# Layer norm 1 folded behind its projection, named ScalarE table sets, and a reordered transition between two stages

**Profiler page.** How to read it: one execution, slowest core, us unless ns; L and a number is a source line. 1 busy time by engine, 2 the same in 40 slices (tenths; PEclk the granted TensorE clock), 3 DMA queues, 4 the chain that set the end, 5 groups by cost and what they waited for, 6 DMA issues and landing times.

```text
span 1100.4 us, 25695 instructions
## 1 busy us (share of the span) xinstructions
PE 888.6 (81%) x5423; PEld 783.4 (71%) x5424; DVE 611.6 (56%) x2002; ACT 621.2 (56%) x1475; POOL 546.2 (50%) x445
## 2 busy tenths in 40 slices
PE   2667788877787786631299999999999999899994
PEld 2566677766676675531288888888888888688884
DVE  3367777775777667520145555555555555355552
ACT  3468888887788876300145555555555554355552
POOL 2204444554355446450055666566666664463774
PEclk9878888888788888875699999999999999899998
DMA  7834444544354433358756666677666668865863
GB/s 252 292 143 176 176 174 165 190 176 172 140 187 171 166 144 111 115 161 273 249 103 106 106 105 107 107 163 162 106 108 106 107 104 202 247 114 138 124 108 44
DMA packets 90816, 167.78 MB, mean 152 GB/s; under 512 B 11921, under 2 KB 76049, under 8 KB 86673
## 3 DMA queue, kind: packets, MB, share of 16 engines
q0 software_dynamic: 41728, 63.04, 30.3%
q1 hardware_dynamic: 47888, 103.10, 28.7%
q10 hardware_dynamic: 1152, 1.12, 0.4%
HBM read 76.66 MB, written 90.55 MB: 152 GB/s over the span
## 4 chain that ended last, share of the span: by engine, by line
PE 49%; DMA 19%; ACT 12%; issue 8%; DVE 8%; SPq 2%; POOLq 1%; POOL 0%; ACTq 0%; DVEq 0%
PE bank L1189 13%; PE bank L1191 13%; PE bank L1190 13%; DMA out<-ysb,dest 8%; DMA ring<-split_w 6%; DMA X<-in_x 4%; PE bank L1243 3%; PE bank L1273 3%; ACT ring L630 2%; DVE shl L968 2%; ACT ring L622 2%; ACT ring L592 1%; ACT L597 1%; ACT L610 1%; DMA xl<-lists 1%
## 5 line engine op out<-in xcount | busy, mean ns | idle before, releaser
L562 POOL DMA_INDIRECT out<-ysb,dest x208 | 324.7, 1561 | 282.1 <-ACT ysb L727 145.5
L528 POOL DMA_INDIRECT lists<-ring,pos x192 | 185.6, 967 | 216.6 <-DVE pos L949 157.6
L1060 DVE TENSOR_TENSOR xTl<-bank,xTh 128x256 fp32r<-128x256 f32 x208 | 88.4, 425 | 226.9 <-ACT xTh L711 209.1
L716 ACT ACTIVATE hTh<-bank 128x256 fp32r<-128x256 f32 x208 | 80.1, 385 | 203.2 <-PE bank L1273 201.4
L1189 PE MATMUL bank<-ring,xTh 128*128 x416 | 184.7, 444 | 2.3 <-issue 1.5
L1190 PE MATMUL bank<-ring,xTh 128*128 x416 | 165.6, 398 | 0.0
L1191 PE MATMUL bank<-ring,xTl 128*128 x416 | 165.6, 398 | 0.0
L711 ACT ACTIVATE xTh<-bank 128x256 fp32r<-128x256 f32 x208 | 80.2, 385 | 127.6 <-PE bank L1243 127.2
L1189 PE MATMUL bank<-ring,hTh 128*128 x416 | 134.7, 324 | 0.3 <-DVE hTl L1066 0.3
L1243 PE MATMUL bank<-cs,xl 128*128 128x128 f32 x416 | 80.4, 276 | 62.5 <-DMA xl<-lists 62.5
L1066 DVE TENSOR_TENSOR hTl<-bank,hTh 128x256 fp32r<-128x256 f32 x208 | 88.4, 425 | 76.2 <-ACT hTh L716 75.7
(11 more groups left out here) (153 smaller groups left out, 1921.5 us busy)
## 6 DMA issues: line engine op xcount, KB each, us to landing
xl<-lists SPq DMA_DIRECT2D x208, 136.5 KB, 2.1
split_w<-ring SPq DMA_DIRECT2D x16, 1536.0 KB, 5.0
ring<-split_w SPq DMA_DIRECT2D x16, 1536.0 KB, 6.6
ring<-in_weights SPq DMA_DIRECT2D x17, 768.0 KB, 5.5
X<-in_x POOLq DMA_DIRECT2D x16, 512.0 KB, 4.7
out<-X SPq DMA_DIRECT2D x16, 512.0 KB, 3.4
out<-ysb,dest POOLq DMA_INDIRECT x208, 3.9
lists<-ring,pos POOLq DMA_INDIRECT x192, 2.7
```

Source lines behind the costliest of these rows:

```text
L528: nc.gpsimd.indirect_dma_start(out=lists, out_offset=bass.IndirectOffsetOnAxis(ap=pos[p][:, i:i + 1], axis=0), in_=x2[p][:, j, :], in_offs ...
L562: nc.gpsimd.indirect_dma_start(out=rows, out_offset=bass.IndirectOffsetOnAxis(ap=dest[u][:, 0:1], axis=0), in_=ysb[u][:], in_offset=None, ...
L716: nc.scalar.activation(hTh[:, u % 2].rearrange("p k t -> p (k t)"), p_hT[u % 2][:, 0:FF], ACT.Copy).then_inc(s_hh, 1)
L1060: nc.vector.tensor_tensor(xTl[:, u % 2].rearrange("p k t -> p (k t)"), p_xT[u % 2][:, 0:D], xTh[:, u % 2].rearrange("p k t -> p (k t)").bi ...
```

**Timings so far.**

| | before |
|---|---|
| median of 3 runs | 1100.44 us |
| the profiled execution's own time | 1102.28 us |
| its span in the profile | 1100.4 us |
| PE, share of the span busy | 81% |
| VectorE (DVE) | 56% |
| ScalarE (ACT) | 56% |
| GpSimd (POOL) | 50% |
| mean granted TensorE clock | 0.902 |

**Computes.**

```python
def layernorm(x):                     # over the 256 features, no weights
    m = mean(x); v = var(x)
    return (x - m) / sqrt(v + 1e-5)

def gnn(X, A, W, a):                  # W is 256 x 128, a is 2 x 128 x 1
    h = X @ W
    e = leaky_relu(h @ a[0] + (h @ a[1]).T, 0.2) + -1e9 * (1 - A)
    return concat([softmax(e) @ h, h])

def ffn(x):                           # 16 experts, top 3 of 16 for each token
    shared = swiglu(x @ shared_gate_up.T) @ shared_down.T
    affinity = sigmoid(x @ gate_w.T)
    sel = top_k(affinity + expert_bias, 3)
    gating = affinity[sel] / (affinity[sel].sum() + 1e-9)
    return shared + sum(gating * (swiglu(x @ expert_gate_up[sel].T) @ expert_down[sel].T))

x = x + gnn(layernorm(x), adj, W, a)
x = x + ffn(layernorm(x))
```

**Patch.** Layer norm 1 is no longer applied to `x`. The mean over the features is taken out of `W` once at the start, by subtracting from each column its mean; a second copy of each group of `x` is loaded by SyncE and transposed as it is; and the factor 1/deviation is applied as the scale of the copy of `h` out of PSUM. The table sets of ScalarE are named around the SiLU. In the transition, the lists are padded as soon as the counts are there, the first two experts' weights are loaded before that, and the weights of experts 3 to 6 are loaded between the tiles of the second stage.

```diff
+LOADED = 2 * (RING - 4)
-        ln1 = sb("ln1", [P, 2, GS, 2], F32)
+        ln1 = sb("ln1", [P, 2, GS], F32)
-        xn1 = in_slot(0, 0, 2 * GS, D).rearrange("p (i j) d -> p i j d", i=2)
+        xin = in_slot(0, 0, 2 * GS, D).rearrange("p (i j) d -> p i j d", i=2)
...
 # SyncE
+            def load_again(c, p, r):
+                wait(sp, s_t1, c - 1)
+                sp.dma_start(xin[:, p], xg[bass.ds(c + 0, 1)].squeeze(0)).then_inc(s_xin[p], 16)
-            stages(sp, (3, expert_weights), (-1, store_group))
+            stages(sp, (4, load_again), (3, expert_weights), (-1, store_group))
             sp.wait_ge(s_wout[0], 16 * (E // 2))
             sp.wait_ge(s_wout[1], 16 * (E // 2))
-            sp.wait_ge(s_rows, 1)
-            for e in range(0, E, 2):
-                pad_list(sp, e, s_pad[0])
             for e in range(2):
                 wait(sp, s_w, 16 * e)
                 sp.dma_start(ring[:, e].bitcast(F32), split_w[e]).then_inc(s_w, 16)
+            sp.wait_ge(s_counted, 1)
+            for e in range(0, E, 2):
+                pad_list(sp, e, s_pad[0])
             stages(sp, (-1, store_group), groups=late_groups)
-            sp.wait_ge(s_w, 16 * 2)
-            sp.dma_start(ring[:, 2].bitcast(F32), split_w[2]).then_inc(s_w, 16)
+            sp.wait_ge(s_rows, 1)
...
             for m in range(AHEAD):
                 load_tile(m, m)
-            for e in range(3, RING):
-                sp.wait_ge(s_w, 16 * e)
-                sp.dma_start(ring[:, e].bitcast(F32), split_w[e]).then_inc(s_w, 16)
+            sp.wait_ge(s_w, 16 * 2)
+            sp.dma_start(ring[:, 2].bitcast(F32), split_w[2]).then_inc(s_w, 16)
             def step_b(j, u, r):
                 if listed(j, AHEAD):
                     load_tile(j + AHEAD, (u + AHEAD) % 8)
-                if listed(j, -4) and not (isinstance(j, int) and j == 4):
-                    next_expert(j - 4)
+                if isinstance(j, int) and j % 2 == 0 and j < LOADED:
+                    e = 3 + j // 2
+                    sp.wait_ge(s_w, 16 * e)
+                    sp.dma_start(ring[:, e].bitcast(F32), split_w[e]).then_inc(s_w, 16)
+                if listed(j, -LOADED):
+                    next_expert(j - LOADED)
...
 # ScalarE
-            def norm1(c, p, r):
-                act.wait_ge(s_ln1[6], c + 1)
-                wait(act, s_t1, c - 1)
-                for j in range(GS):
-                    last = nc.scalar.activation(xn1[:, p, j], X1[...], ACT.Identity, bias=..., scale=...)
-                last.then_inc(s_xn1, 1)
             def copy_h(c, p, r):
-                for i in range(2):
-                    last = nc.scalar.activation(hsb[:, p, 2 * i:2 * i + 2], p_h[i][...], ACT.Copy)
+                act.wait_ge(s_ln1[5], c + 1)
+                for j in range(GS):
+                    at0 = (j % 2) * (O + 2)
+                    last = nc.scalar.activation(hsb[:, p, j], p_h[j // 2][:, at0:at0 + O + 2], ACT.Copy,
+                                                scale=ln1[:, p, j:j + 1])
             def shared_silu(s, p, r):
+                nc.scalar.preload_act_table_set("silu_and_others")
                 for f in range(KF):
                     ...
+                nc.scalar.preload_act_table_set("natural_log_exp_and_others")
-            stages(act, (0, copy_x2T), (-1, shared_silu), (3, norm1), (0, exp_logits), ...
+            stages(act, (0, copy_x2T), (-1, shared_silu), (0, exp_logits), ...
-            stages(act, (-1, shared_silu), (-1, high0), (-1, high1), groups=late_groups)
-            act.wait_ge(s_rows, 1)
+            act.wait_ge(s_counted, 1)
             for e in range(1, E, 2):
                 pad_list(act, e, s_pad[1])
+            stages(act, (-1, shared_silu), (-1, high0), (-1, high1), groups=late_groups)
...
 # VectorE, at the start; newton1(3), the shift of layer norm 1, is gone from its stages
+            nc.vector.memset(mean_of, 1.0 / D).then_inc(s_prep, 1)
+            dve.wait_ge(s_mean, 1)
+            nc.vector.tensor_tensor(wext[:], wext[:], p_h[1][:, 0:O + 2].unsqueeze(1).to_broadcast([P, KD, O + 2]),
+                                    ALU.subtract).then_inc(s_prep, 1)
-            nc.vector.tensor_copy(counts_i[:], cnt[0:1, :])
+            nc.vector.tensor_copy(counts_i[:], cnt[0:1, :]).then_inc(s_counted, 1)
...
 # TensorE
+            for k in range(KD):
+                last = nc.tensor.matmul(p_h[1][:, 0:O + 2], mean_of, wext[:, k], start=(k == 0), stop=(k == KD - 1))
+            last.then_inc(s_mean, 1)
-            def transpose_xn1(c, p, r):
-                pe.wait_ge(s_xn1, c + 1)
+            def transpose_x(c, p, r):
+                pe.wait_ge(s_xin[p], 16 * r + 16)
                 ...
-                        last = nc.tensor.transpose(p_t[k][...], xn1[:, p, j, k * P:(k + 1) * P], ident)
+                        last = nc.tensor.transpose(p_t[k][...], xin[:, p, j, k * P:(k + 1) * P], ident)
```

More of the change, by code:

```diff
@@ L193, in build @@
         hsb = in_slot(2, WX, 2 * GS, O + 2).rearrange("p (i j) d -> p i j d", i=2)
+        mean_of = in_slot(2, WX + 2 * GS * (O + 2), P)
         x2 = [in_slot(3, i * GS * ROW, GS, ROW) for i in range(2)]
@@ L253, in build @@
         s_x = [sem(f"x_loaded{i}") for i in range(2)]
+        s_xin = [sem(f"x_again{i}") for i in range(2)]
         s_wa = sem("wa_product")
@@ L259, in build @@
         s_wout = [sem(f"weights_out{i}") for i in range(2)]
-        s_ln1 = [sem(f"ln1_step{i}") for i in range(7)]
+        s_ln1 = [sem(f"ln1_step{i}") for i in range(6)]
         s_ex1 = [sem(f"guess1_step{i}") for i in range(2)]
         s_ex2 = [sem(f"guess2_step{i}") for i in range(2)]
-        s_xn1 = sem("xn1_ready")
-        s_t1 = sem("xn1_transposed")
+        s_mean = sem("column_means")
+        s_t1 = sem("x_transposed")
         s_xnT = sem("xnT_ready")
@@ L287, in build @@
         s_tb = sem("table_steps")
+        s_counted = sem("counts_ready")
         s_rows = sem("table_rows")
@@ L413, in _ @@
                 sp.dma_start(dst, src).then_inc(s_const, 16)
+            sp.wait_ge(s_const, 16 * CONSTS)
+            sp.dma_start(lists[E * REGION:E * REGION + P, :], pad).then_inc(s_pad_spare, 16)
             def load_weights(m):
@@ L438, in store_group @@
                     s_store[0 if early else 1], 16)
-            stages(sp, (3, expert_weights), (-1, store_group))
+            def load_again(c, p, r):
+                wait(sp, s_t1, c - 1)
+                sp.dma_start(xin[:, p], xg[bass.ds(c + 0, 1)].squeeze(0)).then_inc(s_xin[p], 16)
+            stages(sp, (4, load_again), (3, expert_weights), (-1, store_group))
             sp.wait_ge(s_wout[0], 16 * (E // 2))
             sp.wait_ge(s_wout[1], 16 * (E // 2))
-            sp.wait_ge(s_const, 16 * CONSTS)
-            sp.dma_start(lists[E * REGION:E * REGION + P, :], pad).then_inc(s_pad_spare, 16)
-            sp.wait_ge(s_rows, 1)
-            for e in range(0, E, 2):
-                pad_list(sp, e, s_pad[0])
             for e in range(2):
@@ L500, in step_b @@
                     load_tile(j + AHEAD, (u + AHEAD) % 8)
-                if listed(j, -4) and not (isinstance(j, int) and j == 4):
-                    next_expert(j - 4)
+                if isinstance(j, int) and j % 2 == 0 and j < LOADED:
[4 more added lines that the diff above has]
+                    next_expert(j - LOADED)
             each_tile(sp, step_b)
+            for m in range(SLOTS + DRAIN - LOADED, SLOTS):
+                next_expert(m)
             for i in range(BUFS):
@@ L624, in exp_scores @@
                 last.then_inc(s_exp, 1)
-            def norm1(c, p, r):
-                act.wait_ge(s_ln1[6], c + 1)
-                wait(act, s_t1, c - 1)
-                for j in range(GS):
-                    last = nc.scalar.activation(xn1[:, p, j], X1[:, bass.ds(4 * c + j, 1)].squeeze(1), ACT.Identity,
-                                                bias=ln1[:, p, j, 1:2], scale=ln1[:, p, j, 0:1])
-                last.then_inc(s_xn1, 1)
             def copy_probT(b, p, r):
@@ L649, in copy_h @@
                 wait(act, s_xh1, c - 1)
-                for i in range(2):
-                    last = nc.scalar.activation(hsb[:, p, 2 * i:2 * i + 2],
-                                                p_h[i][:, 0:2 * (O + 2)].rearrange("p (j n) -> p j n", j=2), ACT.Copy)
+                act.wait_ge(s_ln1[5], c + 1)
[3 more added lines that the diff above has]
+                                                scale=ln1[:, p, j:j + 1])
                 last.then_inc(s_hsb, 1)
@@ L698, in _ @@
             high0, high1 = gated_high(0), gated_high(1)
-            stages(act, (0, copy_x2T), (-1, shared_silu), (3, norm1), (0, exp_logits), (2, exp_scores), (3, copy_xnT),
+            stages(act, (0, copy_x2T), (-1, shared_silu), (0, exp_logits), (2, exp_scores), (3, copy_xnT),
                    (1, guess2), (3, split_next), (-1, high0), (2, copy_probT), (-1, high1), (4, guess1), (3, copy_h),
```

(24 more changed lines are left out.)

**Estimate beforehand.** The prediction took the first stage as bounded by a chain through in-order engines, ScalarE its fullest link, and the second stage by TensorE. 1100 - 40 (first stage) - 38 (transition) = 1022 us, range 998 to 1050.

**After the run.** Change in run time: -7.7%.

The changed kernel takes 1017.09 us, the median of four runs (1013.95 to 1018.83), against 1101.68 us for the kernel before on the same chip: a ratio of 0.9234, with a 95% interval from 0.9189 to 0.9279. That is 84 us less (79 to 89), and the forecast was 78.

A forecast was written before the change was run, and what follows sets the result against it.

The forecast's parts named there:

- 40 us for the first stage: First stage: 2.7 us saved for each of 15 groups, 40 us in all.
- 38 us for the transition: Transition: work starts near 490 us of the old scale, less a few us of delays; 38 us saved.
- the four loads go: ScalarE, per group: if the named set serves logarithm and exponential, four table loads of 1.283 us go, 5.1 us.
- the load behind the SiLU: ScalarE: this table load stays, in place of the one ahead of the logits' exponential.
- the 2.7 us per group: First stage: of some 4.6 us on the chain of waits, 2.7 us counted for each of 15 groups.
- the normalisation's 2.07 us: ScalarE, per group: normalising four tiles takes about 2.07 us, counted as lying on the chain of waits.
- the 4.6 us on the chain: First stage, per group: normalisation and the second guess's two table loads, some 4.6 us of ScalarE's 6.6 us loss.
- The second load of x: First stage: 8 MB more on a DMA system that is 45% busy, given no cost.
- an allowance of a few us: Transition: a few us lost when weights and tiles share the queue and ScalarE pads ahead of the last shared group.
- a second stage that stays bound by TensorE: Second stage: itself stays bound by TensorE, with no saving in the sum.

**Why the time fell, and where the prediction's terms were off.**

The total was forecast as 1022 us and is 1017.09 us. That it came so near is partly luck: it is the sum of a term that was too small, 40 us for the first stage (60 us with its start), and one that was too large, 38 us for the transition (21 us).

**The main cause is two lines.** The named table sets, put alone into the kernel before, took it from 1102.01 to 1033.13 us (ratio 0.9396, interval 0.9358 to 0.9434): by that ratio 67 of the 84 us. Each of the two layer norms starts from a guess of 1/deviation, a logarithm and an exponential on ScalarE. Before the change, each of these four had a table load of 1.283 us ahead of it, in every step (one turn of the first stage's pipeline); with the set named they have none. The prediction read this rightly: the four loads go, and the load behind the SiLU takes the place of the one ahead of the logits. The Trainium skill, ScalarE: Activation LUTs, "Table sets: the hidden batching unit", says that a logarithm and then an exponential need one load, since one set holds both. The trace of before disagrees for loads that were put in automatically, with 22 loads at each of the two in 11 groups; it holds once the set is named.

**The step that failed is the 2.7 us per group, 40 us in all, counted for the first stage.** The 15 steps are 65.9 us shorter, 4.4 us each. Nearly all of it lies in eleven full steps: such a step went from 26.6 to 20.5 us, some 6.1 us, and the other four (the first, the ninth and the last two) together hardly changed. With only the named sets added, the 6.1 us can be followed within one step. The chain up to the shared expert's down product (TensorE's last large product in a step) is 4.1 us shorter, and from there to the next step 2.0 us are saved. The prediction had nothing like the second part, TensorE's clock. Before, TensorE waits 3.35 us for the transposed probabilities of the attention (3.4 us in all eleven full steps), works 1.16 us and waits again, 2.34 us in the step followed and 0.9 to 2.4 us in the others; behind that the granted clock is 0.50, which is 1.2 GHz, and the down product's matmuls start every 0.21 us. With both waits at 0.72 us the clock stays at 1.00, 2.4 GHz, and they start every 0.12 us. That the clock is a cause by itself was shown by filling the waits of the kernel before with idle matmuls: nothing was removed, the down product started no earlier, and the kernel was 17 us faster (ratio 0.9848, interval 0.9828 to 0.9868), with 1.9 us less behind the waits in a full step.

**The first part was also larger than counted, and one piece of it lies on VectorE.** The two loads of the second layer norm's guess stand ahead of the wait for the probabilities; they are 2.57 us, and that wait ends 2.5 us earlier in the step. The other 1.6 us come from VectorE. In the kernel before, one small operation between the two low parts of the shared expert's hidden rows, which the down product waits for, takes 1.85 us, where with the named sets it takes 0.15 us. It ends when GpSimd's addition of h into X ends, 343.35 and 343.32 us. VectorE's and GpSimd's timelines of the kernel before:

```profile
341.50 1.85 DVE L807 TENSOR_TENSOR nw<-nw 128x4 f32<-128x4 f32 x1
```

```profile
342.13 1.19 POOL L537 TENSOR_TENSOR X<-X,ring 128x512 f32 x1
```

With only the change of layer norm 1 in the kernel before, the same pair stands in the same place, 1.85 us long, and again the ends agree (337.66 and 337.63 us). In other steps it is the product two operations ahead of it that is drawn out so; from 100 to 400 us, one or the other takes 1.4 to 1.9 us beside nine of GpSimd's twelve additions. Beside the other three it is another operation, two of them with a single input (1.87 and 1.81 us). With the shorter step GpSimd's addition falls elsewhere, where VectorE has slack. This was read from the traces alone; no run moved the addition by itself, so that it causes the 1.6 us is not shown. The Trainium skill, SBUF — State Buffer, "Who interferes with whom", says that a VectorE instruction with two SBUF inputs contends with a GpSimd instruction that reads SBUF; the two operations shown here are of that kind, and their ends, 0.03 us apart, agree.

**Taking layer norm 1 off ScalarE was counted as time on the chain, and it was not.** Put alone into the kernel before it brought 3 us (ratio 0.9972, interval 0.9955 to 0.9990), and on top of the named sets nothing: with the old transition, 1038.05 us with both, 1033.13 us without it. The prediction named the reason, that ScalarE's copy of the transposed tiles out of PSUM then waits for TensorE, and still let the normalisation's 2.07 us stand among the 4.6 us on the chain, of which it counted 2.7. That copy starts 9.66 us into the step in the changed kernel and 9.65 us with the named sets and the old layer norm. The second load of x was counted as nothing because the DMA engines were 45% busy in the middle of the first stage. At the kernel's start they were 76 to 87% busy, and there it shows: the first step begins at 67.5 to 71.9 us in the five kernels with the second load and at 63.3 to 66.3 us in the three without.

**The transition was forecast at 38 us and is worth 21** (1038.05 us with the old order of the transition in the changed kernel, 1017.09 us with the new one). The forecast had the list tiles' work start near 490 us in the profile of the kernel before, less an allowance of a few us, and that allowance was the term that was too small, in two places. The first list tile's transposes start 56.3 us after the last group's first transposes (438.64 and 382.37 us), which is 499 us when laid on the profile of the kernel before: the tile loads wait for the padding, which lands at 435.3 us. And from the first to the sixteenth tile 50.0 us pass, where the full rate of 2.55 us each would give 38.3. Each of the first weight loads takes 6.4 to 7.7 us, SyncE waits for it, and only two list tiles are issued between two of them, 5.1 us of work for TensorE. With four tiles between them, and the loads of later experts moved back as well, the ratio to before went from 0.9234 to 0.9098 (interval 0.9074 to 0.9122), some 15 us; 8.0 us of these lie in the first fifteen tiles, where the distance acts. The other delay that the prediction allowed for, ScalarE's padding ahead of the last shared group, is real but hidden: with ScalarE's padding behind that group the table was ready 10 us earlier relative to the shared sum of the group before, and the first tile load came only 1 us earlier, since it waits for the padding to land.

**What was right:** ScalarE's part of the first stage as the place to look, the four loads that go, TensorE idle in the transition, and a second stage that stays bound by TensorE (501.45 us busy of it before, 502.77 us after). In the profiled executions that stage is 5.5 us longer after the sixteenth tile, and its waits for list tiles from 600 us on grew from 5.3 to 10.6 us. That is not shown to be the change's doing: with only the order of ScalarE's padding different the same stretch took 523.1 us (522.75 before), with 6.6 us of such waits.

**What to carry to other kernels.**

Price a wait of TensorE in a dense loop twice: once for itself and once for the slower matmuls behind it, 1.9 us a step here, which the granted clock of short stretches shows. Before removing work from the fullest engine, look at what it does right after: here 2.07 us taken out ahead of a point where ScalarE waits for TensorE came back mostly as a wait there, while the 2.57 us of loads behind that point shortened TensorE's wait by as much. Where large loads share a queue with the tiles that feed the inner loop, issue one only for as many tiles as cover its duration.

**What the runs showed of the hardware beside this.**

Automatic table loads did not use the set that holds both functions, although it had been loaded by name at the kernel's start: the guesses ahead of the first SiLU needed no load, and after it every logarithm and every exponential of the guesses had its own, 25 of each in the kernel before, 1.283 us long. And idle matmuls paid: 15 more per step, 6.8 us of TensorE's time by their records, made a full step 1.7 us shorter (26.59 to 24.86 us): they lay in waits, and the 24 matmuls of the down product behind them then ran at 2.4 GHz.
